# Cross-attention and mixture of experts: transposed inputs, and q and k projected for two batches at once

### What does this kernel compute?

```python
def _layernorm(x, axis=-1, eps=1e-05):
    m = jnp.mean(x, axis=axis, keepdims=True)
    v = jnp.var(x, axis=axis, keepdims=True)
    return (x - m) / jnp.sqrt(v + eps)

# x = x + xattn(_layernorm(x), context, ...)
q = (x @ Wq).reshape(b, n, HEADS, DIM_HEAD).transpose(0, 2, 1, 3)
k = (context @ Wk).reshape(b, m, HEADS, DIM_HEAD).transpose(0, 2, 1, 3)
v = (context @ Wv).reshape(b, m, HEADS, DIM_HEAD).transpose(0, 2, 1, 3)
scores = jnp.einsum('bhnd,bhmd->bhnm', q, k) * scale
attn = jax.nn.softmax(scores, axis=-1)
out = jnp.einsum('bhnm,bhmd->bhnd', attn, v)
return out.transpose(0, 2, 1, 3).reshape(b, n, HIDDEN) @ Wo + bo

# x = x + ffn(_layernorm(x), ...): softmax gate over 16 experts, the best 3 of each row,
# hidden = relu(x @ W1 + b1); hidden @ W2 + b2, weighted by the three gates
```

### What was edited?

- The host also hands over x and context with each batch transposed (x_t, ctx_t). They are loaded in four blocks of 1, 2, 4 and 9 batches into xT and cT, 1 MB each, which share their space with prod_sb of the end. The transposes by TensorE and ScalarE's copies of xcT are gone, and so are the loads of single context batches.
- The first layer norm is no longer applied to x. A matmul with 1/D in every element gives the mean of Wq's columns, VectorE subtracts it (wqc), and x @ wqc is the centred x @ Wq. The inverse deviation of a row goes into the scale of the exponential and into the negated maximum.
- Batch 0 is projected by itself. From then on a "round" projects q, or k in the next step, for two batches: 256 columns per matmul, two chunks of the hidden dimension into each of the two banks. The round stands ahead of xn2's transpose in a step.
- VectorE's statistics of x, GpSimd's inverse deviations and its additions of the bias are spread: the groups of batches 4 to 15 go to steps 0, 2 and 4. The bias is added in place.

```diff
+        def round_batches(r):
+            lo = (r - 1) // 2 * 2 + 1
+            return lo, min(lo + 2, B)
...
             def step(i, p):
-                if live(i + 2):
-                    if is_step(i, 0):
-                        sp.wait_ge(t_c0, 1)
-                    else:
-                        sp.wait_ge(t_xc, i + 1)
-                    load_c(sp, i + 2, p)
                 if live(i):
+                    if live(i - 1):
+                        sp.wait_ge(t_s, i)
                     sp.dma_start(w1_sb[:, bass.ds(i, 1), :], ...
...
             def step(i, p):
+                if i in (0, 2, 4):
+                    rstd1_of(i // 2 + 2)
+                    bias_of(i // 2 + 2)
...
+            def bring_half(r, half, of, done, ready):
+                lo, hi = round_batches(r)
+                to = qT[pair(lo) % 2] if r % 2 else kT
+                act.wait_ge(done, r)
+                nc.scalar.copy(to[:, 2 * half:2 * half + 2, 0:hi - lo, :],
+                               of[:, 0:2 * (hi - lo), :].rearrange("p (c b) n -> p c b n", c=2)).then_inc(ready, 1)
...
                     last = nc.scalar.activation(prob[p][:, g, c, :], s_ps[g][:, c, :], ACT.Exp,
-                                                bias=nmax[p][:, g, c:c + 1], scale=SCALE,
+                                                bias=nmax[p][:, g, c:c + 1], scale=scale1[:, b:b + 1],
...
-                if live(i - 1) and live(i + 1):
-                    bring_xcT(i + 1, 1 - p)
...
                 if live(i):
                     exps(i, p, 1, nmaxB_ready, expB_ready)
+                if is_step(i, 0):
+                    bring_B(1, oT_ps)
                 if live(i + 1):
-                    bring_q(i + 1, 1 - p)
-                    bring_k(i + 1, 1 - p)
+                    bring_A(round_of(i))
+                    bring_B(round_of(i))
                     bring_v(i + 1, 1 - p)
...
                     normalise_probs(i, p, 0, expA_ready, probA_ready)
-                    if live(i + 2):
-                        normalise1(i + 2, p)
+                    if i in (0, 2, 4):
+                        stats1(i // 2 + 2)
...
-            dve.wait_ge(rstd1_done, 1)
-            normalise1(0, 0)
+            dve.wait_ge(t_mean, 1)
+            dve.wait_ge(wq_in, 16)
+            nc.vector.tensor_tensor(wqc[:, :], wq_sb[:, :], v_ps[:, :], ALU.subtract).then_inc(wqc_ready, 1)
+            scales1(0)
             stats1(1)
-            dve.wait_ge(rstd1_done, 2)
-            normalise1(1, 1)
-            for g in range(2, NG):
-                stats1(g)
+            scales1(1)
...
+            def project_round(r, A=q_ps, C=k_ps):
+                lo, hi = round_batches(r)
+                w = wqc if r % 2 else wk_sb
+                if r % 2:
+                    pe.wait_ge(xT_in[block_of(hi - 1)], 16)
+                    moving = xT[:, lo * N:hi * N]
+                else:
+                    pe.wait_ge(cT_in[block_of(hi - 1)], 16)
+                    moving = cT[:, lo * N:hi * N]
+                project(w, A, (0, 1), moving).then_inc(t_rA, 1)
+                project(w, C, (2, 3), moving).then_inc(t_rB, 1)
...
                 if live(i + 1):
-                    project_q(i + 1, q)
+                    project_round(round_of(i))
                 if live(i - 2):
                     pe.wait_ge(xn2_ready, i - 1)
-                    if live(i + 1):
-                        pe.wait_ge(xcT_ready, i + 2)
                     nc.tensor.transpose(t_ps[:, 0:N], xn2[p][:, :], ident[:, :]).then_inc(t_x2, 1)
-                if live(i + 1):
-                    project_k(i + 1, q)
...
-                if live(i + 2):
-                    transposes(i + 2, p)
                 if live(i):
-                    transpose_probs(i, p, 0, q_ps, probA_ready, qT_ready, t_pA)
-                    transpose_probs(i, p, 1, k_ps, probB_ready, kT_ready, t_pB)
+                    transpose_probs(i, p, 0, q_ps, probA_ready, rA_ready, t_pA)
+                    transpose_probs(i, p, 1, k_ps, probB_ready, rB_ready, t_pB)
```

More of the change, by code:

```diff
@@ L21, with xattn_moe @@
 TOP_K = 3
-def xattn_moe(nc, x, ctx_in, wq, wk, wv, wo, bo, gate, w1, b1, w2, b2, out):
+def xattn_moe(nc, x, x_t, ctx_t, wq, wk, wv, wo, bo, gate, w1, b1, w2, b2, out):
     B, N, D = x.shape
@@ L33, in xattn_moe @@
     STARTS = (0, 1) + tuple(range(GRP, B + 1, GRP))
+    BLOCKS = (0, 1, 3, 7, B)
     NG = len(STARTS) - 1
@@ L95, in xattn_moe @@
         rstd1 = sb("rstd1", [P, B])
+        scale1 = sb("scale1", [P, B])
+        neg_scale1 = sb("neg_scale1", [P, B])
+        mean_of = sb("mean_of", [P, P])
+        wqc = sb("wqc", [P, HID])
         two = range(2)
-        c_sb = [sb(f"c_sb{p}", [P, D]) for p in two]
-        xn1 = [sb(f"xn1{p}", [P, D]) for p in two]
         bn2 = [sb(f"bn2{p}", [P, 6]) for p in two]
@@ L162, in xattn_moe @@
         yg = [sb(f"yg{j}", [P, D]) for j in bufs]
-        prod_sb = sb("prod_sb", [P, B, TOP_K, D])
+        shared = sb("shared", [P, B * TOP_K * D])
+        prod_sb = shared[:, :].rearrange("p (b k d) -> p b k d", b=B, k=TOP_K)
+        xT = shared[:, 0:B * N]
+        cT = shared[:, B * N:2 * B * N]
         x1_now = [sb(f"x1_now{p}", [P, D]) for p in two]
         xn2 = [sb(f"xn2{p}", [P, D]) for p in two]
-        xcT = [sb(f"xcT{p}", [P, 2, N]) for p in two]
-        qT = [sb(f"qT{p}", [P, HC, N]) for p in two]
-        kT = [sb(f"kT{p}", [P, HC, N]) for p in two]
+        qT = [sb(f"qT{p}", [P, HC, 2, N]) for p in two]
+        kT = sb("kT", [P, HC, 2, N])
         v = [sb(f"v{p}", [P, HID]) for p in two]
@@ L194, in xattn_moe @@
         x_in = [sem(f"x_in{g}") for g in range(NG)]
-        c_in = [sem(f"c_in{p}") for p in two]
+        xT_in = [sem(f"xT_in{g}") for g in range(len(BLOCKS) - 1)]
+        cT_in = [sem(f"cT_in{g}") for g in range(len(BLOCKS) - 1)]
+        stats_scaled = sem("stats_scaled")
+        mean_ready = sem("mean_ready")
+        t_mean = sem("t_mean")
+        wqc_ready = sem("wqc_ready")
         wq_in = sem("wq_in")
@@ L208, in xattn_moe @@
         rstd1_done = sem("rstd1_done")
-        xn1_ready = sem("xn1_ready")
         xbo_ready = sem("xbo_ready")
[L212 to L215, removed]
+        t_q0 = sem("t_q0")
+        t_k0 = sem("t_k0")
+        t_rA = sem("t_rA")
+        t_rB = sem("t_rB")
         t_v = sem("t_v")
@@ L223, in xattn_moe @@
         t_lg = sem("t_lg")
[L225 to L228, removed]
+        q0_ready = sem("q0_ready")
+        k0_ready = sem("k0_ready")
+        rA_ready = sem("rA_ready")
+        rB_ready = sem("rB_ready")
         expA_ready = sem("expA_ready")
@@ L354, in is_step, with load_block, block_of, pair @@
             return isinstance(i, int) and i == n
-        def load_c(eng, b, p):
-            eng.dma_start(c_sb[p][:, :], ctx_in[bass.ds(b, 1), :, :].rearrange("a n d -> (a n) d")).then_inc(c_in[p], 16)
+        def load_block(eng, g, to, of, done):
+            lo, hi = BLOCKS[g], BLOCKS[g + 1]
+            eng.dma_start(to[:, lo * N:hi * N].rearrange("d (b n) -> d b n", b=hi - lo),
+                          of[lo:hi, :, :].rearrange("b d n -> d b n")).then_inc(done[g], 16)
+        def block_of(b):
+            return max(g for g in range(len(BLOCKS) - 1) if BLOCKS[g] <= b)
+        def pair(b):
+            return (b + 1) // 2
+        def round_of(i):
+            return i + 2
+        def round_batches(r):
+            lo = (r - 1) // 2 * 2 + 1
+            return lo, min(lo + 2, B)
+        def k_round(b):
+            return 2 * pair(b)
         def fin(g):
@@ L374, in _ @@
         def _(sp):
+            sp.dma_start(wq_sb[:, :], wq).then_inc(wq_in, 16)
             sp.dma_start(x_sb[:, grp(0), :], x_v[:, grp(0), :]).then_inc(x_in[0], 16)
[L376 to L379, removed]
+            load_block(sp, 0, xT, x_t, xT_in)
+            load_block(sp, 1, xT, x_t, xT_in)
+            load_block(sp, 1, cT, ctx_t, cT_in)
+            sp.dma_start(x_sb[:, grp(1), :], x_v[:, grp(1), :]).then_inc(x_in[1], 16)
+            load_block(sp, 2, xT, x_t, xT_in)
+            load_block(sp, 2, cT, ctx_t, cT_in)
+            for g in range(2, NG):
                 sp.dma_start(x_sb[:, grp(g), :], x_v[:, grp(g), :]).then_inc(x_in[g], 16)
+            load_block(sp, 3, xT, x_t, xT_in)
+            load_block(sp, 3, cT, ctx_t, cT_in)
             sp.dma_start(wo_sb[:, :, :], wo.rearrange("(c p) d -> p c d", p=P)).then_inc(wo_in, 16)
@@ L427, in _ @@
             nc.gpsimd.memset(neg_half[:, :], -0.5).then_inc(const_ready, 1)
+            nc.gpsimd.memset(mean_of[:, :], 1.0 / D).then_inc(mean_ready, 1)
             pool.wait_ge(zeroed, 1)
@@ L435, in _, with rstd1_of, bias_of @@
             nc.gpsimd.iota(expert_i[:, :], [[1, E]], base=0, channel_multiplier=0).then_inc(cast_ready, 1)
+            def rstd1_of(g):
+                pool.wait_ge(ve1_done, g + 1)
+                nc.gpsimd.tensor_tensor(rstd1[:, grp(g)], ve1[:, grp(g)], neg_half[:, 0:STARTS[g + 1] - STARTS[g]],
```

(103 more changed lines are left out.)

3 lines of the change are left out of this document (1 added, 2 removed).

### What did one profiled run look like?

One profiled execution on the slowest core, in us unless ns is written; L12 is line 12 of the kernel. 1 busy time (PEld: TensorE's weight loads), 2 busy tenths in 40 slices (PEclk: granted clock), 3 DMA queues, 4 the chain that ended last, 5 costly groups with the idle time before them and its releaser, 6 DMA issues.

```text
span 268.2 us, 6204 instructions
## 1 busy us (share of the span) xinstructions
PE 213.1 (79%) x1750; PEld 180.9 (67%) x1751; DVE 177.5 (66%) x671; ACT 161.0 (60%) x610; POOL 149.6 (56%) x194
## 2 busy tenths in 40 slices
PE   1948999999999999999773209989998998997000
PEld 1737788888988888888662107979987996995000
DVE  1684778988888888988875603555554554654076
ACT  2363889888888889888721104766675675664000
POOL 2399110465656665565678720776776776777200
PEclk9997999999999999999955557999999999999655
DMA  6611499122222231410111335333333333311395
GB/s 214 190 37 53 143 345 257 52 73 74 80 81 79 63 86 61 122 32 21 32 40 50 129 112 122 103 106 92 100 101 99 108 109 89 98 49 49 90 399 167
DMA packets 32010, 28.86 MB, mean 108 GB/s; under 512 B 4208, under 2 KB 29424, under 8 KB 31600
## 3 DMA queue, kind: packets, MB, share of 16 engines
q1 hardware_dynamic: 24816, 17.12, 23.1%
q0 software_dynamic: 3728, 8.46, 8.6%
q10 hardware_dynamic: 3440, 2.97, 3.5%
HBM read 17.97 MB, written 10.57 MB: 106 GB/s over the span
## 4 chain that ended last, share of the span: by engine, by line
PE 68%; DVE 10%; POOL 6%; DMA 6%; issue 5%; ACT 2%; SPq 1%; POOLq 0%; DVEq 0%; ACTq 0%
PE s_ps L1006 11%; PE s_ps L921 6%; PE q_ps L1013 5%; PE q_ps L871 5%; PE k_ps L1013 5%; PE oT_ps L932 5%; PE o_ps L959 5%; PE k_ps L871 4%; PE v_ps L886 4%; POOL lists L473 4%; DVE x L854 4%; PE k_ps L893 3%; PE v_ps L1018 3%; PE oT_ps L1018 2%; PE q_ps L893 2%
## 5 line engine op out<-in xcount | busy, mean ns | idle before, releaser
L518 POOL DMA_INDIRECT results<-yg,xt x64 | 61.3, 957 | 33.3 <-issue 17.1
L473 POOL DMA_INDIRECT lists<-xrow,slot x48 | 55.1, 1149 | 39.1 <-DVE xrow L669 25.4
L545 ACT ACTIVATE prob<-s_ps,nmax 128x128 f32<-128x128 f32 x128 | 45.3, 371 | 14.2 <-DVE nmax L645 14.2
L610 ACT ACTIVATE yg<-y_sb,xt 128x128 f32<-128x128 f32 x64 | 25.7, 402 | 27.5 <-DVE y_sb L840 27.5
L1006 PE MATMUL s_ps<-w_sb,hidT 128*128 x256 | 39.6, 277 | 1.5 <-ACT hidT L613 1.5
L840 DVE TENSOR_TENSOR y_sb<-s_ps,b_sb 128x128 f32<-128x128 f32 x64 | 18.7, 292 | 29.7 <-PE s_ps L1006 29.7
L1006 PEld LDWEIGHTS s_ps<-w_sb,hidT 128*128 128x128 f32 x256 | 33.6, 192 | 2.4 <-issue 2.4
L641 DVE TENSOR_REDUCE smax<-s_ps 128x4 f32<-128x512 f32 x32 | 22.2, 694 | 9.7 <-PE s_ps L921 9.7
L545 ACT ACTIVATION_READ_ACCUMULATOR prob<-s_ps,nmax 128x1 f32 x128 | 26.8, 209 | 0.0
L793 DVE TENSOR_TENSOR prob<-prob,rsum 128x512 f32<-128x512 f32 x32 | 23.6, 736 | 1.1
L845 DVE TENSOR_TENSOR hid<-q_ps,b_sb 128x256 f32<-128x256 f32 x32 | 13.6, 425 | 12.9 <-PE q_ps L1013 8.9
(11 more groups left out here) (137 smaller groups left out, 487.2 us busy)
## 6 DMA issues: line engine op xcount, KB each, us to landing
xt<-lists SPq DMA_DIRECT2D x64, 65.0 KB, 1.9
w_sb<-in_L_ffn_W SPq DMA_DIRECT2D x32, 128.0 KB, 2.7
b_sb<-in_L_ffn_b SPq DMA_DIRECT2D x1, 2048.0 KB, 8.0
prod_sb<-results SPq DMA_DIRECT2D x4, 384.0 KB, 6.3
prod_sb<-results ACTq DMA_DIRECT2D x4, 384.0 KB, 7.1
lists<-filling ACTq DMA_DIRECT2D x1, 1040.0 KB, 11.0
b_sb<-in_L_ffn_b SPq DMA_DIRECT2D x1, 1024.0 KB, 10.7
results<-yg,xt POOLq DMA_INDIRECT x64, 2.2
```

Source lines behind the costliest of these rows:

```text
L473: pool.indirect_dma_start(lists, bass.IndirectOffsetOnAxis(ap=slot[q][:, k:k + 1], axis=0), xrow[b % ROWS][:, k, :], None).then_inc(listed ...
L518: pool.indirect_dma_start(results, bass.IndirectOffsetOnAxis(ap=xt[j][:, DEST:DEST + 1].bitcast(I32), axis=0), yg[j][:, :], None).then_inc ...
L545: last = nc.scalar.activation(prob[p][:, g, c, :], s_ps[g][:, c, :], ACT.Exp, bias=nmax[p][:, g, c:c + 1], scale=SCALE, accum_out=psum_row ...
L610: nc.scalar.activation(yg[k][:, :], y_sb[k % 2][:, :], ACT.Copy, scale=xt[k][:, GATE:GATE + 1]).then_inc(yg_ready, 1)
```

### What were the times without the change?

| | us |
|---|---|
| median of 3 runs | 270.25 (269.76 to 270.75) |
| the profiled execution, its own time | 269.96 |
| span of its profile | 268.2 |
| TensorE, VectorE, ScalarE, GpSimd busy | 213.1, 177.5, 161.0, 149.6 |
| the same four busy in the 40 us from 90 to 130 | 40.00, 35.73, 34.96, 25.24 |
| first scores start (batch 0, batch 1) | 11.77, 22.15 |
| one step of the pipeline, from scores to scores, at 91 | 7.54 |
| multiplication of probabilities by 1/sum, half a batch, at 89 and at 19 | 0.69, 1.57 |
| stretch of the tiles of experts | 155 to 250 |

### Faster or slower?

Slower: a run takes 2.3% more time than it did.

The changed kernel takes 276.30 us (median of 4 runs, 276.13 to 276.56) against 270.11 us before: 1.0228 times as long, 95% interval 1.0196 to 1.026, so 6.2 us slower. The profiled execution took 276.43 us, its span is 274.6 us. The forecast was 267.8 us, 264.2 to 270.9.

The account below looks back on a forecast made before the run. TensorE was taken to bound the attention pipeline. From 270.11 us, -2.5 us net at the start, -0.3 us in steady steps and +0.3 us for GpSimd's later additions gave 267.8 us, range 264.2 to 270.9 us.

Parts of the forecast that it names:

- TensorE bounds the attention: Steady step: the chain of waits stays on TensorE, about 7.53 us; two transposes (0.16 and 0.11 us) go, projected columns stay.
- TensorE would wait about 0.5 us in the middle of a step: Behind the round, TensorE waits about 0.5 us for xn2's transpose, ScalarE's copy of xn2T and wake-up.
- The wait for xn2 that was to go: Before xn2's transpose in a steady step: today's wait for VectorE's xn2 goes, gaining about 0.25 us.
- ScalarE would have less to do: Steady step: ScalarE's copy of xcT goes along with TensorE's two transposes.
- The strongest way to be slower: The mid-step wait delays exponentials and projection copies, banks come free late; step 7.8 us, 3.8 us over 14 steps, about 271.8 us.
- The start would gain 2.5 us: Before the second batch's scores: spread statistics and bias additions, against some 1 us of added work, net -2.5 us.
- The spreading would cost 0.3 us in later steps: GpSimd's bias additions, moved into later steps, cost +0.3 us.
- The end would stay: The expert stage and the end of the kernel stay unchanged.

### Why was the prediction wrong?

The main cause: the steady step of the attention pipeline got longer, 7.96 us for 7.54, where the prediction had it at 7.5. Two things make it, and each was taken away by itself and both together. The exponential's scale is now a column of SBUF, and that makes each of the eight exponentials of a step 0.09 us slower (mean 461 ns for 371). And the whole projection stands ahead of the transpose of xn2, so TensorE waits for ScalarE's copy of xn2T. With a number as scale (which leaves the row's inverse deviation out, so this kernel measures a cost and doesn't compute the reference) the step is 7.71 us, with the transpose between the halves of the projection 7.76 us, with both 7.48 us. In time: 276.3 us for the change, 274.1 us with the number alone, 276.2 us with the transpose moved alone, 273.0 us with both. About 2.4 us more came from statistics and GpSimd work spread into the early steps, and 2.3 us were won ahead of batch 1's scores.

Point by point:

- **TensorE bounds the attention, and of its work only the two transposes of x and context go.** Right as to the work: the projections took 1.92 us (1.06 + 0.86) after and 1.98 us before (1.09 + 0.89). But the kernel before was bounded by TensorE's work only by a small margin. With the number as scale and the transpose moved, the step fell to 7.48 us, 0.06 us below that kernel, and not to about 7.2, because xn2 comes out of VectorE behind both halves' maxima, and its transpose can start only 2.24 us after the scores.
- **TensorE would wait about 0.5 us in the middle of a step.** Right in kind, and near in size: 0.34 us of the chain runs through ScalarE and its hand-overs, and the gate matmuls take 0.40 us for 0.13 us, together 0.6 us. The wait for xn2 that was to go did go, but it was worth 0.16 us (the transpose of xn2 with its wait took 0.28 us before and 0.12 us after), not 0.25. These three terms and the transposes alone give 7.54 - 0.27 - 0.06 - 0.16 + 0.61, or 7.66 us, near the 7.71 us measured with the number as scale.
- **ScalarE would have less to do.** This is the step that failed. The prediction counted the dropped copy of xcT (0.38 to 0.39 us a step) and gave the exponential its old duration. Its scale had become a column, and 8 x 0.09 = 0.72 us a step came on top, on the one engine whose copies free the banks that TensorE needs next; this term, which the prediction had at nothing, made the steady step 0.25 us longer. The row that would have warned was on the page before: 371 ns for 128 exponentials with one column operand, the bias. The Trainium skill, page "ScalarE: Activation LUTs", section "What ACT_TABLE_LOAD costs", states that each [128,1] pointer operand adds about 93 ns to an ACTIVATE; this case's traces agree, with 90 ns (461 less 371).
- **The strongest way to be slower** was named as a wait in the middle of the step that makes the banks come free late, with a step of 7.8 us, for 271.8 us. Late banks there were: the two groups of four transposes of the probabilities took 0.31 us more (0.07 + 0.63 + 0.49 us for 0.88), and 0.25 us of it go with the number as scale. But the middle wait alone didn't do it: with the number as scale that wait was still there, and the two groups took 0.49 and 0.44 us. The wait used up slack, from about 0.8 us between the copies out of the banks and the transposes into them to 0.3 us, and the column's 0.72 us then stuck out. In the kernel before, with the slack whole, the column lengthened most steady steps by only 0.06 us. It made that kernel 3.5 us slower all the same (273.5 us), more than half of it in the step of batch 1, in the last two steps and behind the last scores.
- **The start would gain 2.5 us.** Right: 2.3 us, scores of batch 1 at 19.85 for 22.15 us, and those of batch 0 at 10.97 for 11.77 us although a mean, a subtraction and a wide round came ahead of them. With statistics and bias put back ahead of the pipeline the same scores start at 22.52 us and the kernel takes 279.05 us: the gain came from the spreading.
- **The spreading would cost 0.3 us in later steps.** Mis-sized: about 2.4 us. With the statistics ahead of the pipeline the steps of batches 2 to 5 take 7.95 or 7.96 us each, with the spreading 7.97, 8.10, 8.64 and 9.56 us. The prediction priced GpSimd's additions by their length and not by what stands behind them. GpSimd waited 4.86 us for VectorE's statistics ahead of its lists, and its inverse deviation for the second layer norm came late behind them, so TensorE waited 1.38 us for xn2 in the step of batch 5. Moving GpSimd's part behind its lists, on top of the number as scale and the moved transpose, brought that step from 11.20 to 8.58 us and the time from 1.0101 to 1.0045 of the kernel before. It wasn't tried on the changed kernel by itself. That VectorE's statistics between the two halves' normalisations make the step of batch 4 long is argued and not shown apart.
- **The end would stay.** The tiles of experts did, to 0.1 us (102.9 us both times); the stretch ahead of them grew by 0.8 us. Of it 0.5 us lie between the last scores and the first tile's transpose (33.04 for 32.56 us). The runs put these down to the column: with only a column added, the kernel before has 32.97 us there, and the changed kernel with the number as scale 32.46 us. The other 0.3 us, between that transpose and the tile's second matmul (4.67 for 4.34 us), stay with the number as scale, and their cause stays open.

What stays open is whether the change could pay in full: with all that these runs took back, it is still 1.0045 times the time of the kernel before (1.002 to 1.0069), and the row's inverse deviation, which those kernels leave out, would still have to be applied somewhere.

### What carries over to other kernels?

Before an operand is changed from a number to a column, or work is folded into a scale, multiply what the operand adds by the instruction's count, and look at what waits behind that engine. In a pipeline that is balanced to a few tenths of a microsecond, removing work from the busiest engine buys little until the next two paths are known; write each of them down with its slack. A background task on an in-order engine costs what it delays behind itself, its own wait for input included.

### What did the runs show of the hardware?

- An exponential of 128x128 in FP32 from PSUM took 371 ns with a number as scale and 460 to 467 ns with a column, and the pitch went from 0.345 to 0.435 us. All eight kernels agree, four with a number and four with a column, with both kinds in either order of the work.
- ScalarE's other instructions were longer too in the four kernels with the column, though they are the same instructions: from 60 to 126 us the copies of the transposed probabilities took 0.63 to 0.65 us for 0.58 to 0.59, the copy of v 0.63 to 0.65 for 0.59, and the 128x384 copy of rows 0.56 to 0.57 for 0.51 to 0.52. The runs don't show why.
- TensorE's clock fell after a stall. In the kernel with the number as scale and the moved transpose, TensorE waited 2.24 us for xn2 in the step of batch 5, after it had been busy for 2.00 of the 2 us from 52 to 54 and for 1.56 from 54 to 56 us. The granted clock was 1.00 from 56 to 58 us, 0.70 from 58 to 60 and 0.50 (the lower of its two levels, 1.2 GHz) from 60 to 62 us, while TensorE had work from 58 us on; in the changed kernel, which waited 1.38 us there, it stayed at 1.00. The step took 11.20 us and 9.56 us.

```profile
57.81 0.33 PE L979 MATMUL t_ps<-ident,xn 128*128 128x128 f32 x1 [2.24 <-DVE xn L750]
```

- A tiny VectorE instruction can be held until GpSimd's instruction ends. The negated maximum (128x4) took 0.23 us as a rule with a column as multiplier, but 1.32 us beside GpSimd's addition of the bias, and 0.70 to 2.22 us beside its fill (a memset of 128x4128, 3.53 us), by how late in the fill it began; in all eight kernels it ended 0.02 to 0.04 us after the fill. A number as multiplier didn't spare it: in the kernel before it took 1.02 us there, for 0.17 us as a rule. The Trainium skill, page "GPSIMD Engine Reference", section "1. Specifications", states that GpSimd's SBUF interfaces are shared with VectorE, with contention for VectorE instructions in a 2-port performance mode or with two SBUF inputs. The softmax multiplications fit that: both of their inputs lie in SBUF, and they took 1.57 us beside the addition of the bias for 0.69 us. Which of the two cases the negated maximum is, these runs don't show.
